# Attention: the maximum's scores of two heads in the two 64-row halves of TensorE, with row buffers of their own, and the loop over groups written out

**Profiler page.** The page is one execution under the profiler, slowest core; times in us unless marked ns, Lnnn a source line. Parts: engine busy times, 40 slices in busy tenths (PEclk is TensorE's granted clock), DMA queues, the critical chain, the costliest instruction groups (busy, mean ns, idle before and its releaser), DMA issues. The chain is left out here.

```text
span 1211.8 us, 21932 instructions
## 1 busy us (share of the span) xinstructions
PE 1065.1 (88%) x6878; PEld 691.1 (57%) x6878; DVE 835.0 (69%) x1504; ACT 505.1 (42%) x1090; POOL 264.3 (22%) x413
## 2 busy tenths in 40 slices
PE   1788898888989999816899989989998999998998
PEld 1667677766767878602344444434444444436887
DVE  2888878889765666556777757767776777703575
ACT  1322213222112333301566657656665666672111
POOL 1233378333113666611000000000000000000021
PEclk7699999999998999955999989999999999998999
DMA  8400000000000232364233332332343434000012
GB/s 265 161 0 0 1 1 1 0 0 1 1 35 27 79 103 78 93 132 65 32 54 55 54 55 37 50 50 28 54 54 55 54 53 54 2 2 1 0 46 93
DMA packets 46011, 58.38 MB, mean 48 GB/s; under 512 B 12136, under 2 KB 24808, under 8 KB 45936
## 3 DMA queue, kind: packets, MB, share of 16 engines
q1 hardware_dynamic: 39360, 55.27, 22.4%
q10 hardware_dynamic: 6576, 2.06, 1.1%
HBM read 40.13 MB, written 16.78 MB: 47 GB/s over the span
## 5 line engine op out<-in xcount | busy, mean ns | idle before, releaser
L1250 DVE TENSOR_REDUCE att_part_max<-att_ring 128x2 f32<-128x1024 f32 (+3 forms) x384 | 355.1, 956 | 129.8 <-PE att_ring L1076 68.7
L1179 ACT ACTIVATE att_probs<-att_scores 128x512 f32<-128x512 f32 (+3 forms) x768 | 330.4, 495 | 208.0 <-PE att_scores L1108 170.3
L1076 PE MATMUL att_ring<-att_k_rows,att_q_rows 96*128 96x512 bf16 (+3 forms) x768 | 214.8, 344 | 48.7 <-DMA att_k_rows<-k_parts 30.6
L1105 PE MATMUL att_scores<-att_q_rows,att_k_rows 99*128 99x512 bf16 (+3 forms) x768 | 220.5, 333 | 15.5 <-issue 9.1
L1121 PE MATMUL att_o<-att_probs,att_v_rows 128*32 128x512 f32 (+3 forms) x1536 | 157.3, 497 | 0.9 <-ACT att_probs L1179 0.7
L1105 PEld LDWEIGHTS att_scores<-att_q_rows,att_k_rows 99*128 99x128 bf16 x768 | 75.4, 99 | 137.4 <-ACT att_probs L1179 78.2
L1076 PEld LDWEIGHTS att_ring<-att_k_rows,att_q_rows 96*128 96x128 bf16 x768 | 70.0, 101 | 129.8 <-DVE att_part_max L1250 52.1
L1079 PE MATMUL att_ring<-att_ident_b,att_triangle 128*128 128x128 bf16 x512 | 108.2, 230 | 0.0
L1211 POOL TENSOR_TENSOR att_neg_parts<-att_neg,att_one 128x32 bf16<-128x32 f32 x16 | 4.0, 251 | 476.1 <-DVE att_neg L1255 476.1
L1108 PE MATMUL att_scores<-att_ident_b,att_triangle 128*128 128x128 bf16 x512 | 103.7, 223 | 0.0
L371 PE MATMUL ffn_y_bank<-w_hi,ffn_xt_lo 128*128 128x512 f32 x192 | 80.2, 418 | 0.7 <-DVE x L547 0.4
(11 more groups left out here) (165 smaller groups left out, 1912.1 us busy)
## 6 DMA issues: line engine op xcount, KB each, us to landing
att_q_rows<-q_parts SPq DMA_DIRECT2D x96, 128.0 KB, 4.3
att_k_rows<-k_parts SPq DMA_DIRECT2D x90, 128.0 KB, 7.1
q_parts<-qkv_parts SPq DMA_DIRECT2D x48, 128.0 KB, 2.3
k_parts<-qkv_parts SPq DMA_DIRECT2D x48, 128.0 KB, 2.3
x<-in_L_attn_data SPq DMA_DIRECT2D x4, 1024.0 KB, 12.8
out<-x SPq DMA_DIRECT2D x16, 256.0 KB, 2.1
v_then_o<-in_L_ffn_W_base SPq DMA_DIRECT2D x1, 1024.0 KB, 6.3
mask_in<-in_L_attn_mask SPq DMA_DIRECT2D x1, 1024.0 KB, 9.2
```

Source lines behind the costliest of these rows:

```text
L1076: last = nc.tensor.matmul(bank[:, s, 0:w], q_rows[buf][0:ROWS, h, i * P:(i + 1) * P], k_rows[buf][0:ROWS, h, half * D:half * D + w], start ...
L1105: last = nc.tensor.matmul(bank[:, 0:z - a], k_rows[buf][0:ROWS + 3, h, j * P:(j + 1) * P], q_rows[buf][0:ROWS + 3, h, a:z], start=True, st ...
L1179: nc.scalar.activation(probs[t % NPROB][:, h, 0:z - a], scores[n % NSCORE][:, 0:z - a], ACT.Exp, scale=float(HD) ** -0.5).then_inc(exped, 1)
L1250: nc.vector.tensor_reduce(part_max[:, :, hp, i, half], bank[:, :, 0:w], AX.X, ALU.max).then_inc(ring_done, 1)
```

**Old kernel.**

- median of 3 runs: 1212.8 us (1211.72 to 1213.37)
- the profiled execution: 1213.79 us, span 1211.8 us
- PE busy: 1065.1 us (88%)
- DVE busy: 835.0 us (69%)
- ACT busy: 505.1 us (42%)
- maximum's reductions, L1250 (DVE): 384, 355.1 us
- maximum's scores, L1076 (PE): 768, 214.8 us
- scores, L1105 (PE): 768, 220.5 us
- values, L1121 (PE): 1536, 157.3 us
- triangles, L1079 and L1108 (PE): 512 each, 108.2 and 103.7 us

**Reference program.**

```python
q = _apply_rotary((x @ wq).reshape(b, s, H, HD), cos, sin)   # H = 32, HD = 16, s = 1024
k = _apply_rotary((x @ wk).reshape(b, s, H, HD), cos, sin)
scores = jnp.einsum('bqhd,bkhd->bhqk', q, k) * scale
scores = jnp.where(causal[None, None], scores, jnp.finfo(scores.dtype).min)
probs = jax.nn.softmax(scores, axis=-1)
out = jnp.einsum('bhqk,bkhd->bqhd', probs, v).reshape(b, s, d)
return out @ wo
```

**Modification.** The maximum's scores take four of the six products (64 rows), for two heads at a time: heads 0 and 1 of a group in rows 0 to 63, heads 2 and 3 in rows 64 to 127. They read new buffers q_max and k_max, filled by sixteen loads a group; the score buffers go from three to two and are loaded one group ahead instead of two. Both matmuls of a unit now stand before its triangles. The loop over groups is written out. The ones in k_rows are written by GpSimd instead of VectorE, ScalarE's first load waits for nothing, and ORDER is another string.

```diff
-    NBUF = 3
+    NBUF = 2
+    NVROWS = 3
...
-        v_rows = [sb(f"v_rows{i}", [P, QT, GH, 32]) for i in range(NBUF)]
+        q_max = [sb(f"q_max{i}", [P, 2, S], BF16) for i in range(NBUF)]
+        k_max = [sb(f"k_max{i}", [P, 2, S], BF16) for i in range(NBUF)]
+        v_rows = [sb(f"v_rows{i}", [P, QT, GH, 32]) for i in range(NVROWS)]
...
-        ORDER = ("sssvmsmsmssmssmssvsssmvvmssmssmsvsmssmsvmss"
-                 "msvsmsmssmsmsvsmsmmsssvssmsmsvssmsmsvvmsssm")
+        ORDER = ("ssmssmvsmssmssmsvsssvmsssmvsmssmsvssmsmvssm"
+                 "smssvsmsmssmsmsvsmssmmsvsmssmvmssmsvsmsvsms")
...
-        def turns(eng, turn, steps=None, per=0):
-
-            turn(0, 0, 0)
-            rounds = (GROUPS - 4) // NBUF
-            with eng.Fori(0, rounds) as i:
-                if steps:
-                    steps.enter(i, per * NBUF)
-                for k in range(NBUF):
-                    turn(i * NBUF + (1 + k), (1 + k) % NBUF, i + (1 + k) // NBUF)
-                if steps:
-                    steps.leave(rounds)
-            for G in range(1 + rounds * NBUF, GROUPS):
+        def turns(turn):
+
+            for G in range(GROUPS):
                 turn(G, G % NBUF, G // NBUF)
...
+        def load_max_rows(eng, which, G):
+
+            buf = G % NBUF
+            head, tok = (G % 8) * (GH * HD), (G // 8) * S
+            rows, parts = {"q": (q_max, (0, 0, 1, 1)), "k": (k_max, (0, 1, 0, 1))}[which]
+            for s in range(2):
+                for r, part in enumerate(parts):
+                    src = g.scratch[which][part, head + s * 2 * HD:head + (s + 1) * 2 * HD, tok:tok + S]
+                    a = s * HALF_ROWS + r * HD
+                    eng.dma_start(rows[buf][a:a + HD, :, :], src.rearrange("(h r) t -> r h t", h=2)).then_inc(max_rows_loaded[buf], 16)
...
             def turn(G, buf, cycle):
-                if not isinstance(G, int) or G + 2 < GROUPS:
+                if G + 1 < GROUPS:
                     at_least(sp, scored, G * NK)
-                    load(G + 2, (buf + 2) % NBUF)
+                    load_rows(sp, "q", G + 1, (buf + 1) % NBUF)
+                    load_rows(sp, "k", G + 1, (buf + 1) % NBUF)
+                if G + 2 < GROUPS:
+                    sp.wait_ge(neg_ready, G + 1)
+                    load_max_rows(sp, "q", G + 2)
+                    load_max_rows(sp, "k", G + 2)
                 if not is_last(G):
                     sp.wait_ge(ring_done, turned(G))
-                    load_max(after(buf, cycle)[0])
-
+                    load_neg((buf + 1) % NBUF)
+
+            load_max_rows(sp, "q", 0)
             load_rows(sp, "q", 0, 0)
+            sp.dma_start(wo[:], g.wo_in).then_inc(wo_loaded, 16)
+            load_max_rows(sp, "q", 1)
+            load_max_rows(sp, "k", 1)
             sp.wait_ge(rows_loaded[0], LOADS)
-            sp.dma_start(wo[:], g.wo_in).then_inc(wo_loaded, 16)
-            sp.wait_ge(ones_ready, NBUF)
-            load(1, 1)
             sp.wait_ge(ring_done, NU + 1)
-            load_max(0)
-            turns(sp, turn)
-            sp.wait_ge(max_loaded[(GROUPS - 1) % NBUF], 16 * (GROUPS // NBUF + 1))
+            load_neg(0)
+            turns(turn)
+            sp.wait_ge(max_loaded[(GROUPS - 1) % NBUF], 16 * (GROUPS // NBUF))
...
                 at_least(pe, ring_done, base + n - NRING + 1)
                 for s in range(2):
-                    h = s * 2 + hp
-                    last = nc.tensor.matmul(bank[:, s, 0:w], q_rows[buf][0:ROWS, h, i * P:(i + 1) * P],
-                                            k_rows[buf][0:ROWS, h, half * D:half * D + w], start=True, stop=not diagonal)
-                    if diagonal:
+                    r = slice(s * HALF_ROWS, (s + 1) * HALF_ROWS)
+                    last = nc.tensor.matmul(bank[:, s, 0:w], q_max[buf][r, hp, i * P:(i + 1) * P],
+                                            k_max[buf][r, hp, half * D:half * D + w], start=True, stop=not diagonal)
+                if diagonal:
+                    for s in range(2):
                         last = nc.tensor.matmul(bank[:, s, w - P:w], triangle[:, 0, :], ident_b[:], start=False, stop=True)
                 last.then_inc(ring_ready, 1)
...
+                pe.wait_ge(rows_loaded[buf], (cycle + 1) * LOADS)
                 pe.wait_ge(max_loaded[buf], cycle * 16 + 16)
...
-                                pe.wait_ge(rows_loaded[(buf + k) % NBUF], (cycle + (buf + k) // NBUF) * LOADS + LOADS)
-                            max_unit(unit[1], base, n, bank, (buf + k) % NBUF)
+                                pe.wait_ge(max_rows_loaded[(G + k) % NBUF], ((G + k) // NBUF + 1) * MAX_LOADS)
+                            max_unit(unit[1], base, n, bank, (G + k) % NBUF)
 
             pe.wait_ge(ready, 1)
-            pe.wait_ge(rows_loaded[0], LOADS)
+            pe.wait_ge(max_rows_loaded[0], MAX_LOADS)
             for n, u in enumerate(UNITS):
                 max_unit(u, 0, n, ring[n % NRING], 0)
             turn_max(0, NU, ring[NU % NRING], 1)
-            pe.wait_ge(pool_ready, 2 * NBUF)
-            turns(pe, turn)
-            value(GROUPS - 1, (GROUPS - 1) % NBUF, NT - 1)
+            pe.wait_ge(pool_ready, 2 * NVROWS)
+            pe.wait_ge(ones_ready, NBUF)
+            turns(turn)
...
-            act.wait_ge(ones_ready, 1)
+            load_max_rows(act, "k", 0)
             load_rows(act, "k", 0, 0)
...
+                at_least(pool, ones_ready, i)
+                nc.gpsimd.memset(k_rows[i][ROWS:ROWS + 3, :, :], 1.0).then_inc(ones_ready, 1)
+            pool.wait_ge(ones_ready, NBUF)
...
-            for i in range(NBUF):
-                nc.vector.memset(k_rows[i][ROWS:ROWS + 3, :, :], 1.0).then_inc(ones_ready, 1)
```

More of the change, by code:

```diff
@@ L913, in attention @@
         rows_loaded = [sem(f"rows_loaded{i}") for i in range(NBUF)]
+        max_rows_loaded = [sem(f"max_rows_loaded{i}") for i in range(NBUF)]
         max_loaded = [sem(f"max_loaded{i}") for i in range(NBUF)]
@@ L934, in attention @@
         LOADS = 12 * 16
+        MAX_LOADS = 16 * 16
+        HALF_ROWS = P // 2
         def queries(half, j):
@@ L955, in ring_plan @@
                 plan += [("max", u, 1) for u in UNITS[0 if is_first(G) else HU:]]
-                after_next = UNITS[:HU] if not isinstance(G, int) or G + 2 <= last else []
+                after_next = UNITS[:HU] if G + 2 <= last else []
                 plan += [("max", u, 2) for u in after_next[:TURN_LATE]] + [("turn",)]
@@ L1001, in woven @@
             assert not plan
-        def turns(eng, turn, steps=None, per=0):
-            turn(0, 0, 0)
-            rounds = (GROUPS - 4) // NBUF
-            with eng.Fori(0, rounds) as i:
-                if steps:
-                    steps.enter(i, per * NBUF)
-                for k in range(NBUF):
-                    turn(i * NBUF + (1 + k), (1 + k) % NBUF, i + (1 + k) // NBUF)
-                if steps:
-                    steps.leave(rounds)
-            for G in range(1 + rounds * NBUF, GROUPS):
+        def turns(turn):
+            for G in range(GROUPS):
                 turn(G, G % NBUF, G // NBUF)
         def is_last(G):
-            return isinstance(G, int) and G == GROUPS - 1
+            return G == GROUPS - 1
         def is_first(G):
-            return isinstance(G, int) and G == 0
+            return G == 0
         def after(buf, cycle):
@@ L1039, in _, with load_neg @@
         def _(sp):
[L1040 to L1044, removed]
+            def load_neg(buf):
                 sp.dma_start(q_rows[buf][ROWS:ROWS + 3, :, :].rearrange("c h (i t) -> c (h i) t", t=P), neg_turned[:]).then_inc(max_loaded[buf], 16)
             def turn(G, buf, cycle):
-                if not isinstance(G, int) or G + 2 < GROUPS:
+                if G + 1 < GROUPS:
                     at_least(sp, scored, G * NK)
-                    load(G + 2, (buf + 2) % NBUF)
+                    load_rows(sp, "q", G + 1, (buf + 1) % NBUF)
[4 more added lines that the diff above has]
+                    load_max_rows(sp, "k", G + 2)
                 if not is_last(G):
                     sp.wait_ge(ring_done, turned(G))
-                    load_max(after(buf, cycle)[0])
+                    load_neg((buf + 1) % NBUF)
+            load_max_rows(sp, "q", 0)
             load_rows(sp, "q", 0, 0)
+            sp.dma_start(wo[:], g.wo_in).then_inc(wo_loaded, 16)
+            load_max_rows(sp, "q", 1)
+            load_max_rows(sp, "k", 1)
             sp.wait_ge(rows_loaded[0], LOADS)
-            sp.dma_start(wo[:], g.wo_in).then_inc(wo_loaded, 16)
-            sp.wait_ge(ones_ready, NBUF)
-            load(1, 1)
             sp.wait_ge(ring_done, NU + 1)
-            load_max(0)
-            turns(sp, turn)
-            sp.wait_ge(max_loaded[(GROUPS - 1) % NBUF], 16 * (GROUPS // NBUF + 1))
+            load_neg(0)
+            turns(turn)
+            sp.wait_ge(max_loaded[(GROUPS - 1) % NBUF], 16 * (GROUPS // NBUF))
         @block.tensor
@@ L1109, in score, with value @@
```

(38 more changed lines are left out.)

**Outcome.** The edit cost 1.5% of the run time.

The changed kernel takes 1233.6 us (median of 4 runs, 1227.42 to 1251.16) against 1213.09 us before; the ratio is 1.0154, 95% interval 1.0114 to 1.0193. So it is slower: by 20.5 us between the medians, and by 1.5% in the ratio, which leaves out the execution of 1251.16 us as more than 1.5% above the quickest. The profiled execution took 1227.42 us, the quickest of them.

The account below looks back on a forecast made before the run. The prediction took TensorE to set the pace inside attention. From 1212.8 us it added 7 for row halves and took off 15 for the loop and 5 for the first maximum: about 1199 us, range 1140 to 1230.

Parts of the forecast that it names:

- The added loads, 16 more a group: Loads of the maximum's rows: with most of a 31 us period to land, they were expected to cause no wait.
- running two heads side by side halves 7.7 us a group: The maximum's score matmuls on TensorE: pairing heads in row halves saves 3.84 us a group, 58 us over 15 groups.
- entering and leaving the row halves takes more than that back, 4.3 us: TensorE's array-shape changes: 24 units at 0.18 us a group; net of the halving +0.5 us a group, +7 us in all.
- near 1140 us: Kernel time forecast if changing array shape costs nothing for row halves.
- writing the loop out saves 15 us: Group loop: writing it out removes the pauses at three back-edges, clock recovery included, minus 15 us.
- the first maximum starts about 5 us sooner: Kernel start: 1 MB needed instead of 1.5 MB, and ScalarE's load not waiting for VectorE's memsets, minus about 5 us.
- The strongest way to the slower side, 1239 us: Row-half units on TensorE: exposed weight loads, about 0.29 us a unit, add 3.1 us a group; slower had chance 0.28.

**Why the prediction was wrong.**

The main cause of the slowdown is that the new rows for the maximum arrive late, and this the prediction had ruled out. With nothing changed but these sixteen loads issued ahead of the twelve loads of score rows, and of the wait that stands before those, the kernel took 1205.0 us instead of 1233.6 us, and so was faster than the kernel before (1212.7 us beside it). In the kernel before, the maximum read its rows from the twelve loads themselves. Its queue in one group:

```profile
...
848.44 2.75 SPq L1033 DMA_DIRECT2D att_q_rows<-q_parts  x6
851.27 2.72 SPq L1033 DMA_DIRECT2D att_k_rows<-k_parts  x6
...
```

The last was issued at 854.0 us, 11.3 us before TensorE first read those rows at 865.3 us. In the changed kernel twelve loads begin at the same point of a group (14.4 us behind GpSimd's split of the maxima, against 14.2 us before), the maximum's sixteen stand behind them, and 4.9 us are left from the last issue to the need.

- **"The added loads, 16 more a group, have most of a 31 us period to land; I expect no wait." This is the step that failed.** The prediction gave the loads most of a period, but they stand behind a wait and behind twelve others, and their rows are wanted about half a period after those begin. In one group the queue stands still for 10.6 us until earlier scores are done, starts at 885.3 us, spends 5.5 us on issuing the twelve, and issues the last of the sixteen at 898.3 us; TensorE wants them at 903.2 us and gets them at 906.0 us. There were 11 such waits between the groups, 12.8 us in all, the longest 2.8 us. What can be read before any run is the issue time, 2.7 us for six loads in the kernel before, the wait that stands ahead of them, and whose use comes first.
- **A wait cost about twice its length.** In the profiled execution the four groups that began with waits of 2.02 to 2.81 us took 36.0 to 38.1 us at a mean granted clock of 0.91 to 0.95; the others, with waits of 1.04 us at most, took 31.1 to 33.5 us at 1.00. In the profiled executions, late loading cost 22.3 us over 14 groups (474.3 against 452.0 us) for 12.8 us of waiting: most of the rest comes with the clock, which went from 2.4 down to 1.2 GHz after each of the four longest waits. Between the medians late loading cost 28.6 us, between the whole profiled executions 23.8 us: the profiled one was the quickest, and what the others lost beyond it stands in no trace.
- **That running two heads side by side halves 7.7 us a group, and that entering and leaving the row halves takes more than that back, 4.3 us: right in kind, a little too small.** Where only the maximum's matmuls were put back over all 128 rows, with zeros in the other head's half, the early-loading kernel fell from 1205.0 to 1195.7 us and a group from 32.36 to 31.68 us. So the row halves cost 0.68 us a group net, where I had estimated 0.5. Entering took about 0.10 us, leaving about 0.11 us more than the streaming; I had put 0.18 us on both together. A pair of 512 columns saves 0.21 us, just that; with 128, 256 or 384 columns there is less to save. By these figures 24 units would cost 1.2 us a group net (24 x 0.21 us, less 3.84 us). The measured 0.68 us is less, at least in part because not every unit pays extra for entering: two of the 24 stand right behind a burst of value matmuls, and there a unit starts 1.00 us after the burst does, in row halves as at full height. Whether the rest of the difference is of the same kind was not traced. The Trainium skill, TensorEngine Tiling (Array Packing), section Tiling Modes, says that changing the tiling mode drains TensorE; the gaps here agree with it, at 0.10 and 0.11 us a change. The lower end of the range, "near 1140 us" with a free change of shape, is 1135 us by the prediction's own terms.
- **That writing the loop out saves 15 us: right, a little too large.** The kernel before with only its loop written out took 13.1 us less, and its groups took 31.40 us without the three long ones of 35.9 to 37.6 us.
- **That the first maximum starts about 5 us sooner, as its rows come sooner: about right in size, in part for another reason.** The first negated maxima were ready at 561.4 us instead of 567.6 us of the profiled spans. But the rows were not the only thing the first maximum waited for: with only the loop written out, the same wait of 30.3 us ended with VectorE's cast of the identity matrix, which stood behind VectorE's three memsets of 3.5 us. The change moved these to GpSimd, and in the changed kernel the cast was done at 527.1 us and the first maximum started, on its rows, at 536.7 us. The written-out loop, the earlier start, the new buffers, the extra loads and the new ORDER together, without row halves and late loads, came to 1195.7 us, only 3.9 us below the loop alone. The group period of 31.68 us there, 0.28 us above that of the old ORDER, takes back about 4 us; which part of the difference makes it was not tried.
- **The strongest way to the slower side, 1239 us, with exposed weight loads that make entering and leaving 0.29 us a unit**, came near the measured time by luck. With the loads in time, row halves cost 0.68 us a group, not 3.1 us, and entering and leaving took 0.21 us a unit.

As steps from one kernel to the next, by the medians: 1212.7 us; minus 13.1 for the loop; minus 3.9 for start, buffers, extra loads and ORDER; plus 9.2 for the row halves; plus 28.6 for the late loads; 1233.6 us. Without the execution of 1251.16 us the last step is 27.7 us.

**What to carry to other kernels.**

When a change adds loads to a queue, list the queue's order beside the order of use: a load that is due first must not stand behind loads, or behind a wait, that belong to a later use. Narrower array shapes pay only if the work between two changes of shape is long against entering and leaving: here 0.21 us, which a whole pair of 512 columns only balances. A narrow unit right behind other narrow work, here the value matmuls, paid nothing extra for entering; whether more of that would have paid was not tried. And read the price of a pause on TensorE with the granted clock after it, not from the pause alone.

**What was not expected of the hardware.**

Waits of 2.0 to 2.8 us on TensorE, in groups otherwise at a granted clock of 1.00, were each followed by a stretch at 1.2 GHz; in the same execution waits for these rows of 1.04 us and less were not. The length of a pause does not settle it alone: after the same wait of 1.49 us behind the last split, the granted clock stayed at 1.00 over 10 us in the kernel before and was 0.83 in that kernel with its loop written out. The same 64 KB loads landed 2.2 to 2.3 us after their issue when they stood first in the queue, and 5.6 to 6.8 us after it behind twelve others.

Row halves did run side by side: a pair of 512 columns and its way out took 0.32 us, where two such matmuls one after the other took 0.43 us at full height. The Trainium skill, TensorE: Matmul & The Clock Gate, Part 3 on packing small matmuls, says that matmuls placed in different tiles of the array run concurrently; the trace agrees. The change of shape took the gain back.
